# A macaron block (FFN, causal attention, FFN) on one core: the order of the attention's steps read from a table

## The edit

The formulas that gave every step a place in time are replaced by a table. A row of it belongs to a group of four blocks; its first four parts stand behind the group's four ST (and the ACC), the fifth behind the values (PV) of the group before. The last row stands at the end of the pass: its first part ahead of the last four PV, its second behind them. The letters are PROJ (P), PART (A), Q, K, S, D, SUM (U) and Y; `S4*3` is three scores of tile 4. The plan "last" leaves out the steps for the next head. The plan "first" is as before.

```diff
+MINUS_AHEAD = S_AHEAD - 1
+NAMES = {"P": "PROJ", "A": "PART", "Q": "Q", "K": "K", "S": "S", "D": "D", "M": "MINUS", "U": "SUM", "Y": "Y"}
+
+
+
+ORDER = """
+S3 P6 S3 S4 P7 S4 A6 A7 S4*2 S3*2 D3 |  |  |  | 
+ | S4*3 | S5 | S5*2 S4 | U0 Q6 K6 Q7
+S5 | D4 S5 K7 S5*2 P8 | S5 | S6*2 | U1
+D5 |  | S7 P9 Y0 | S6*4 A8 | U2 Y1
+S6 S7 |  | S6 | S7 D6 | U3 Q8 K8 S7*2
+P10 |  | S7 A9 | S7 Y2 | 
+S8 | S8*3 | S7 A10 S8 D7 S8 |  | U4 Q9 K9
+ |  | S8*2 | S8 | U5 S9 S8 Q10 Y3
+P11 | S8 Y4 S8 A11 | K10 S9 | D8 S9*2 | S9 P12 S9*2
+ |  | S9*3 |  | S9 S10
+S10*2 | S9 | D9 S10*2 | A12 Y5 | U6
+S10*2 | S10 |  | Q11 P13 K11 | 
+S11 Q12 | S11 K12 | S10 | S10*3 S11 D10 | S11
+A13 | S11 | S11*2 |  | U7 S11 Y6 S12
+ | S11 |  |  | S11 S12
+S12 S11*2 |  | D11 Q13 | P14 S12 | U8 K13 S12
+Y7 S12*2 | S13 S12 |  |  | Y8
+S12*2 | S13 |  | S12*3 S13 | U9
+ | S12 | S13 A14 S12 S13 S12 | D12 S13 | 
+ |  | S13*5 |  | U10 Q14
+ | S13 K14 S13 |  | S13 S14 | P15
+S13 |  | S13 S14 | Y9 D13 S14 | A15
+ | P0 | Y10 |  | 
+S14 | S14 | S14*3 | S14*3 | U11 Q15 S14
+K15 P1 | A0 S14*3 | P2 | S15 | 
+ |  | S15 | S15 S14 D14 S15 | 
+ |  |  | S15*3 A1 | U12
+S15*2 |  |  |  | S15
+P3 S15 | S15 |  | S15*2 A2 Q0 | 
+ |  | S15*2 | D15 | A3 P4
+ |  |  |  | U13 K0 Q1 K1 A4
+ |  | Q2 K2 Y11 | S0 P5 | S0*2
+ | Y12 S1 |  |  | U14
+S1 A5 Q3 |  | K3 S0 | Q4 K4 D0 S2 | 
+S1*2 Y13 S2 D1 | S2 Q5 Y14 U15 K5 S2 D2 Y15
+"""
...
-            for t in range(AHEAD, tiles):
-                a = self.start[t] - t - 4
-                tile(t, max(a - 12, 0), max(a - 7.5, 2.5), max(a - 3.5, 5))
-            for u in range(S_AHEAD, tiles):
-                a = self.start[u] - u - 4
-                scores(u, max(a, 0), max(a + u, 2.5))
-            for u in range(tiles):
-                g = (self.start[u + 1] - 1) // GROUP
-                timed.append((GROUP * (g + 2 if u >= 5 else g + 1) + 3.9, ("SUM", u)) if u < tiles - 1 else (end + 3.9, ("SUM", u)))
-                if u < tiles - 1:
-                    timed.append((GROUP * (g + 3) + 1.5, ("Y", u)))
...
-                for t in range(AHEAD):
-                    proj = end - 32 + 4 * t if t < STAGE_SLOTS else end - 10 + 2 * (t - STAGE_SLOTS)
-                    turn = end - 11.5 + t if t < STAGE_SLOTS else end + 2 * (t - STAGE_SLOTS)
-                    tile(t, proj, proj + 4.5, turn)
-                for u in range(S_AHEAD):
-                    scores(u, *[(end - 7, end - 5), (end - 3.5, end - 1.5), (end + 5, end + 6)][u])
-            timed.sort(key=lambda x: x[0])
...
+            rows = [[part.split() for part in row.split("|")] for row in ORDER.strip().splitlines()]
+            chunks_of = {u: [(h, c) for h in range(heads) for c in range(self.chunks(u))] for u in range(tiles)}
+
+            def put(codes):
+
+                for code in codes:
+                    name, (n, times) = NAMES[code[0]], (code[1:] + "*1").split("*")[0:2]
+                    n = int(n)
+                    ahead = n < (S_AHEAD if name in ("S", "D") else MINUS_AHEAD if name == "MINUS" else AHEAD)
+                    if name not in ("SUM", "Y") and ahead and which == "last":
+                        continue
+                    if name == "S":
+                        for _ in range(int(times)):
+                            self.steps.append(("S", n) + chunks_of[n].pop(0))
+                    else:
+                        self.steps.append((name, n))
+
+            def values(g):
+                for i in range(GROUP * g, GROUP * (g + 1)):
+                    u, j = self.blocks[i]
+                    self.steps.append(("PV", i))
+                    if j == u:
+                        self.steps.append(("RAW", u))
+                    if which == "body" and i == self.start[tiles - 1] + AHEAD - 1:
+                        self.steps.append(("MOVE",))
+
+            for g in range(groups):
+                for i in range(GROUP):
                     self.steps.append(("ST", GROUP * g + i))
                     if GROUP * g + i >= 2:
                         self.steps.append(("ACC", GROUP * g + i - 2))
-                    self.steps += mine[len(mine) * i // n:len(mine) * (i + 1) // n]
-                if n <= 0:
-                    self.steps += [("ACC", i) for i in range(end - 2, end)] + [s for at, s in timed if end <= at < end + 1]
+                    put(rows[g][i])
                 if g >= 1:
-                    for i in range(GROUP * (g - 1), min(GROUP * g, end)):
-                        u, j = self.blocks[i]
-                        self.steps.append(("PV", i))
-                        if j == u:
-                            self.steps.append(("RAW", u))
-                        if which == "body" and i == self.start[tiles - 1] + AHEAD - 1:
-                            self.steps.append(("MOVE",))
-                if g == groups:
-                    self.steps += [s for at, s in timed if end + 1 <= at < end + 4.5]
-                    self.steps += [s for at, s in timed if end + 4.5 <= at]
-                else:
-                    self.steps += sums
+                    values(g - 1)
+                put(rows[g][GROUP])
+            self.steps += [("ACC", i) for i in range(end - 2, end)]
+            put(rows[groups][0])
+            values(groups - 1)
+            put(rows[groups][1])
...
-            self.steps.append(("Y", tiles - 1))
```

More of the change, by code:

```diff
@@ L80, in __init__ @@
         end = self.start[tiles]
-        fills = {g: [] for g in range(end // GROUP + 1)}
         timed = []
@@ L116, in __init__ @@
-            if which == "body":
-                for t in range(AHEAD):
-                    proj = end - 32 + 4 * t if t < STAGE_SLOTS else end - 10 + 2 * (t - STAGE_SLOTS)
-                    turn = end - 11.5 + t if t < STAGE_SLOTS else end + 2 * (t - STAGE_SLOTS)
-                    tile(t, proj, proj + 4.5, turn)
-                for u in range(S_AHEAD):
-                    scores(u, *[(end - 7, end - 5), (end - 3.5, end - 1.5), (end + 5, end + 6)][u])
-            timed.sort(key=lambda x: x[0])
```

## What the kernel has to compute

```python
def macaron(x):
    x = x + 0.5 * ffn(layernorm(x), w_gate, w_up, w_down)      # silu(x Wg) * (x Wu), then Wd; weights int32 / 127
    x = x + attention(layernorm(x), Wq, Wk, Wv, Wo)
    return x + 0.5 * ffn(layernorm(x), w_gate, w_up, w_down)

def attention(x):                                              # g: 4 query heads for each key head
    q, k, v = rope(x @ Wq), rope(x @ Wk), x @ Wv
    scores = einsum('bkgqd,bkpd->bkgqp', q, k) * 64 ** -0.5    # causal mask
    return einsum('bkgqp,bkpd->bkgqd', softmax(scores), v) @ Wo
```

## Baseline

| | before |
|---|---|
| median of 3 runs | 2539.11 us (2538.82 to 2543.4) |
| profiled execution | 2539.77 us, span 2537.9 us |
| granted TensorE clock, mean | 0.972 |
| TensorE (PE) busy | 2385.4 us, 94% |
| GpSimd (POOL) busy | 1695.4 us, 67% |
| VectorE (DVE) busy | 1484.9 us, 59% |
| ScalarE (ACT) busy | 1040.4 us, 41% |

### One profiled run, no edit

One profiled execution on the slowest core, in us unless ns is written; L12 is line 12 of the kernel. 1 busy time (PEld: TensorE's weight loads), 2 busy tenths in 40 slices (PEclk: granted clock), 3 DMA queues, 4 the chain that ended last, 5 costly groups with the idle time before them and its releaser, 6 DMA issues.

```text
span 2537.9 us, 50244 instructions
## 1 busy us (share of the span) xinstructions
PE 2385.4 (94%) x12980; PEld 1696.7 (67%) x13092; DVE 1484.9 (59%) x3418; ACT 1040.4 (41%) x2131; POOL 1695.4 (67%) x1619
## 2 busy tenths in 40 slices
PE   7889998999899999999987999989998999999998
PEld 6667665766566666666866666657665766666667
DVE  5576645665466646664555665456645666466544
ACT  4334443443434444443433444434343444434433
POOL 5547785677667776776434577847785777667763
PEclk9999998999899999999999999989998999999989
DMA  4000000000000000000100000000000000000001
GB/s 129 0 1 2 1 1 2 1 1 2 2 1 2 1 1 1 1 1 1 50 18 1 1 1 2 1 2 1 1 1 2 2 1 1 1 1 1 1 1 33
DMA packets 11670, 17.86 MB, mean 7 GB/s; under 512 B 496, under 2 KB 10224, under 8 KB 11376
## 3 DMA queue, kind: packets, MB, share of 16 engines
q1 hardware_dynamic: 8448, 8.39, 1.0%
q0 software_dynamic: 1088, 3.67, 0.6%
q10 hardware_dynamic: 1840, 2.36, 0.3%
HBM read 10.22 MB, written 4.19 MB: 6 GB/s over the span
## 4 chain that ended last, share of the span: by engine, by line
PE 72%; issue 14%; POOL 7%; DVE 5%; DVEq 1%; ACT 0%; POOLq 0%; ACTq 0%
PE bank L990 18%; PE bank L975 17%; PE bank L973 11%; PE bank L963 9%; PE bank L938 6%; PE bank L1010 5%; POOL split L465 4%; PE bank L1002 2%; PE bank L949 2%; DVE attnT L797 2%; POOL work L508 1%; DVE recipT L788 1%; DVE recipT L792 1%; PE bank L876 0%; DVE bank L769 0%
## 5 line engine op out<-in xcount | busy, mean ns | idle before, releaser
L508 POOL TENSOR_TENSOR work<-work 128x512 f32<-128x512 f32 x960 | 1257.0, 1312 | 142.8 <-PE bank L1002 55.0
L622 ACT ACTIVATE work<-bank 128x512 f32<-128x512 f32 x1088 | 650.1, 599 | 854.2 <-PE bank L975 408.2
L975 PE MATMUL bank<-split 128*128 128x512 f32 x2176 | 684.4, 396 | 0.0
L766 DVE TENSOR_REDUCE chunk_max<-bank 128x1 f32<-128x512 f32 (+1 forms) x768 | 479.2, 641 | 257.7 <-PE bank L963 253.7
L990 PE MATMUL bank<-work,values 128*64 128x256 f32 x4352 | 529.2, 385 | 0.3 <-ACT work L622 0.3
L973 PE MATMUL bank<-diag,ones_r 128*128 128x512 f32 x1088 | 492.6, 453 | 37.0 <-ACT values L582 12.5
L963 PE MATMUL bank<-split 128*128 128x512 f32 (+2 forms) x1280 | 456.6, 402 | 4.8 <-DVE chunk_max L769 4.6
L975 PEld LDWEIGHTS bank<-split 128*128 128x128 f32 x2176 | 412.6, 190 | 70.2
L990 PEld LDWEIGHTS bank<-work,values 128*64 128x64 f32 x4352 | 287.9, 136 | 198.5 <-issue 54.1
L484 POOL TENSOR_TENSOR rotated<-rope_a,rope_b 128x320 f32<-128x320 f32 x128 | 111.5, 871 | 368.2 <-DVE rope_b L756 367.9
L769 DVE CUSTOM_DVE_ANT_0 bank<-bank,causal 128x384 f32<-128x384 f32 (+3 forms) x512 | 283.6, 563 | 119.3 <-PE bank L963 111.0
(11 more groups left out here) (77 smaller groups left out, 2163.7 us busy)
## 6 DMA issues: line engine op xcount, KB each, us to landing
res<-in_L_attn_hidden_states SPq DMA_DIRECT2D x8, 512.0 KB, 3.7
out<-res SPq DMA_DIRECT2D x8, 512.0 KB, 2.9
wqkv<-in_L_attn_Wq POOLq DMA_DIRECT2D x2, 512.0 KB, 8.8
wout<-in_L_attn_Wo POOLq DMA_DIRECT2D x4, 256.0 KB, 11.1
work<-in_L_ffn_w_gate ACTq DMA_DIRECT2D x1, 768.0 KB, 4.9
work<-in_L_ffn_w_up ACTq DMA_DIRECT2D x1, 768.0 KB, 7.9
work<-in_L_ffn_w_down ACTq DMA_DIRECT2D x1, 768.0 KB, 11.8
cos_t<-rope_cos POOLq DMA_DIRECT2D x1, 512.0 KB, 13.8
```

The lines of the kernel that those rows point to most:

```text
L508: nc.gpsimd.tensor_tensor(row_acc[:, u % 2, :], probsT[:, i % P_SLOTS, :], other, ALU.add).then_inc(added, 1)
L622: nc.scalar.activation(probsT[:, i % P_SLOTS, :], ring_bank[plan.bank(s)][:, :], ACT.Exp).then_inc(exp_done, 1)
L766: nc.vector.tensor_reduce(cell, src, AX_X, ALU.max).then_inc(ring_emptied["dve"], 1)
L975: last = nc.tensor.matmul(sb_, keys[:, part, j * P:(j + 1) * P], queries[:, :, u * P:(u + 1) * P], start=False, stop=(part == 1 and j < u))
```

## Measured

Change in run time: -2.8%.

The changed kernel takes 2469.55 us (median of 4 runs, 2469.24 to 2470.88) against 2539.73 us for the kernel before on the same chip: a ratio of 0.9722, interval 0.9705 to 0.9739, or 70.2 us less. The forecast was 2508 us, a gain of 31 us; the measured gain is more than twice that.

What follows compares the result with a forecast made beforehand. TensorE bounds the kernel, so an order saves only waits and their clock cost: 2539 - 18 + 10 - 10 = 2521 us if the clock still falls, down to about 2466 if it holds; forecast between, 2508, range 2455 to 2533.

Steps and rivals of the forecast that it cites:

- inside the pass I expect small gains, 10 us in all: Within each pass, away from its end: the new order saves a little, 10 us over the run.
- The wait of the last row sum for GpSimd: At the end of each of eight passes: 3.52 us wait, 23.8 us in all, of which 18 us go.
- GpSimd's earlier relief: Next head's first projections and splits come one to four groups earlier, so GpSimd reaches the pass end with less behind it.
- more work of TensorE behind the last block to cover the wait: Pass end: two output products and a few more scores before the last row sum, 2 us more cover for 3.5 us.
- The last output product's wait: Pass end: less work ahead of it, so it waits for VectorE's chain; plus about 1.2 us a pass, 10 us.
- The clock: Pass end: clock likelier than not (6 in 10) still falls; where it holds, up to 55 us more gained.
- The rival, new waits from runs of scores that fill the six banks: Up to five scores outrun VectorE; one 1.9 us wait a pass costs 15 us, two 30, time 2569; slower 0.12.

## Review

### Why the prediction missed the size of the gain

The new order made the kernel 70.2 us faster (2539.73 to 2469.55 us, ratio 0.9722); forecast was 31 us faster, to 2508 us, in a range of 2455 to 2533. The main cause is that each of the eight passes of the attention lost waiting time of TensorE at both of its ends, and the new table removes most of it at both. With the new order at the pass start alone (the first six groups of four blocks) the kernel took 2508.05 us, 32.4 us less. With the new order at the pass end alone it took 2513.76 us, 26.7 us less. With both it took 2484.08 us, 54.6 us less; the new order of the middle of the pass gives the remaining 14.5 us, most of them without a wait that accounts for them (below).

One pass of the loop, from its first block to the next pass's first block, divides as follows. Length and idle time are from the windows over that stretch; the third column is half of the time that TensorE was busy while the granted clock stood at 0.50 (1.2 instead of 2.4 GHz), the fourth is what is left.

| order | pass, us | TensorE idle | lost to the clock | rest |
|---|---|---|---|---|
| before | 269.40 | 11.31 | 5.05 | 253.04 |
| new at the pass start only | 265.86 | 8.15 | 5.27 | 252.44 |
| new at the pass end only | 265.41 | 9.42 | 2.95 | 253.05 |
| new at both ends | 260.56 | 6.27 | 1.71 | 252.58 |
| after | 258.96 | 5.59 | 2.54 | 250.83 |

Of 10.4 us a pass, 5.7 us are waits, 2.5 us the clock, 2.2 us the rest. The trace of the order with both ends holds all 16 matmuls of the causal mask in this pass and the four others hold two or three of them, so its second and last column compare less exactly.

**Step that failed: "inside the pass I expect small gains, 10 us in all".** They were 32.4 us at the start and 14.5 us in the middle. The reading behind the step was that TensorE is busy nearly without a break inside a pass. It was, but for two waits of 1.4 to 1.6 us per pass, 12.5 us for ScalarE's copy of the values and 10.4 us for a row maximum on VectorE, which the list of TensorE's waits before held, as its third and sixth entries. The first wait has a cause that the order alone makes. VectorE multiplies a tile by its reciprocal sums into one of two buffers, and the product for tile 2 must wait until the output product of tile 0 has been issued on TensorE; in the old order that output product stood behind the row sum of tile 2. VectorE stood still 3.11 us with the rotary products behind it. Moving that one output product ahead, and nothing else, took 13.7 us off the kernel (2525.84 us, ratio 0.9945), and the waits for the values' copy were gone. The second wait was gone when the row sums and output products of the first tiles were placed as in the new table, so that two chains of sum, transpose, reciprocal and product no longer follow each other directly; but that kernel took 2535.94 us, only 3.6 us less, since later sums made GpSimd wait 7.62 us for its buffer and TensorE then 1.85 us for a split, in each of the eight passes. What the new table adds at the start is a placing of sums, projections and turns that avoids both. Of the 32.4 us that the new start gave, 19.0 us are these two kinds of wait (the copy's fell to 3.9 us, the row maximum's went), and TensorE's idle time fell by 24.2 us in all; how the rest divides was not tried.

**The wait of the last row sum for GpSimd: right in size, partly by luck.** The prediction counted 18 of its 23.8 us as gone; 19.0 us went. It took the eight passes as alike. The wait was about 3.5 us in six passes and 1.48 us in the last pass of each batch; in the six it went whole, 21 us, and in the two it grew to 2.41 us. Its mechanism was right with the weights misjudged. It named two causes, GpSimd's earlier relief and more work of TensorE behind the last block to cover the wait, which it put at 2 us. With only the next head's projections and splits moved earlier the kernel took 2520.04 us, 20.4 us less, and the wait fell from 3.52 to 1.03 us. With only the covering steps moved it took 2537.57 us, 2.8 us less, and the wait was still 2.54 us, with the next wait 0.7 us longer. So the relief took 2.5 us off the wait and the cover 1.0 us.

**The last output product's wait: right mechanism, smaller sum.** It was to grow by 1.2 us a pass, 10 us in all. It grew from 0.32 to 1.36 us in the six passes that are not the last of a batch, 6.2 us. The total for this releaser fell all the same, from 14.8 to 12.0 us, as the waits of 0.57, 0.26 and 0.28 us inside each pass disappeared.

**The clock: the wrong question.** The prediction asked whether the clock would still fall at the pass end (6 in 10), and priced the fall at 55 us over eight passes, of which its forecast counted 13 (2521 to 2508). It still falls, but for a shorter time: below full in one slice of ten microseconds (0.66) instead of in two (0.79 and 0.52). Before, the clock fell in the wait for GpSimd and the wait for issue lay in the low stretch (0.50 from 665.9 to 679.5 us); after, only the wait for issue stands ahead of it (0.50 from 651.5 to 658.2 us). Where the loop is left and no wait for issue follows, the slices from 930 to 950 us stood at 0.78 and 0.88 before, and no slice of the same pass end is below full after. The price was too high as well, since a low clock costs only while TensorE works: in the loop's pass it cost 5.05 us before, not 6.9, and 2.54 us after; over the whole run the clock gave back 16.6 us. The Trainium skill ("TensorE: Matmul & The Clock Gate", section "Loop structure matters more than you think") says that whether matmuls stay warm, at the full clock, is determined by the loop nest. The traces bear this out one level further in: the loops are the same in both kernels, and the order of the steps inside them alone took the mean granted clock from 0.972 to 0.981.

**The rival, new waits from runs of scores that fill the six banks:** it did not come about. After, the waits for a row maximum are 4.3 and 3.5 us in the whole run, fewer than before.

**What stays open.** The rest column falls by 2.2 us a pass; in the whole run it is 17.2 us, the 33.8 us of busy time less the 16.6 us of the clock. Most of it, 1.75 us a pass, lies between the order with both ends new and the changed kernel, so as far as these two traces compare it comes with the middle of the pass. In the nine orders that were profiled beside the changed kernel's the rest of this pass lay between 252.4 and 254.3 us, so a part of the 2.2 us may be scatter. One explanation, that it comes from fewer changes between matmuls of plain float32 and of the rounded kind (992 before, 888 after), was tried with an order that has 672: TensorE was busy 2387.7 us against 2385.4 us before. In one pass the rest was 254.3 against 253.0 us. That gives the explanation no support; since that order also puts other steps side by side, a small cost of the changes is not ruled out. No other explanation was tried.

### What to carry to other kernels

When every engine walks one list, look for a step on a second engine that waits for a later entry of the list on the first: the idle time of VectorE before one product (3.11 us) stood in the trace, and one step moved took half a per cent off the kernel. Before pricing a wait at the end of a chain, look at what the late engine did just before it. If it was busy throughout, its own earlier work has to move, and more cover on the waiting engine gains little (20.4 us against 2.8 us here). Add up all waits of the bounding engine, the small regular ones too: the two of about 1.5 us a pass made 22.9 us here, as much as the conspicuous one at the pass end (23.8 us).

### What the runs showed of the hardware

- A single wait of 1.85 us of TensorE in an otherwise full stretch, at the same place in each of eight passes, was followed in four of them by a granted clock of 0.83 over ten microseconds; in the other four the clock stayed at 1.00. In the kernel before, waits of 1.38 and 1.56 us, ten microseconds apart at the pass start, left the clock at 1.00.
- The wait for issue at the loop's turn grew when the waits ahead of it became shorter: from 2.42 to 3.25 us at the same boundary. With the projections moved alone, where the row sum's wait was 1.03 us, it was 3.27 us. Part of what a shorter wait gives is taken back there.
- The same product on VectorE (128 x 256, two inputs) took 0.42 us in one place and 1.18 us in another. In the second GpSimd was adding at the same time. Of the 128 such products in the trace of the kernel before, the 40 that ran while GpSimd did nothing all took 0.42 or 0.43 us, and those beside its work between 0.42 and 1.49 us. The row maxima of 128 x 384, which read a PSUM bank, took 0.54 to 0.56 us in either case. In the timeline of the kernel before:

```profile
693.54 2.77 POOL L508 TENSOR_TENSOR work<-work 128x512 f32<-128x512 f32 x2
...
695.41 1.18 DVE L797 TENSOR_TENSOR attnT<-attn_raw,recipT 128x256 f32<-128x256 f32 x1 [0.19 <-DVE recipT L792]
...
696.52 0.54 DVE L766 TENSOR_REDUCE chunk_max<-bank 128x1 f32<-128x384 f32 x1
...
697.12 0.50 PE L973 MATMUL bank<-diag,ones_r 128*128 128x512 f32 x1 [1.38 <-DVE chunk_max L766]
```

That long product stands in front of the row maximum for which TensorE waited 1.38 us.
